# A transformer layer pair on one core: the last expert split into two token halves, and two stretches of VectorE and GpSimd work put in another order

## The diff under test

Three parts.

1. The last expert of the second half is run as 8 tiles of 256 tokens in place of 4 tiles of 512: first the four slices for tokens 0 to 255 of the half, then the four for tokens 256 to 511, each pass into its own PSUM bank. The sum of the first pass (`last_sum(0)`, tiles 4 and 5) stands on PE behind `down` of the fifth of these eight tiles, and three `down` follow it. On DVE the last `gated` is `gated_last(0)` and `gated_last(1)`, with the first residual between them. The two steps `ve = var + eps` at this place go from DVE to GpSimd (`inv_std`, two instructions in place of one).
2. In the prologue, DVE takes the reciprocal of chunk 1 by itself (`inverse_sums`), copies out chunk 0's weights, and then does chunk 1's product. `prep_evac(0)` goes behind `wt_evac(1)`. The low part of the first expert's W1 is split: 256 columns on DVE ahead of `wt_evac(1)` (counter `w1_split_d`), 256 on GpSimd between `inv_rms(0)` and `inv_rms(1)`.
3. The maximum over partitions is reduced in two parts: columns of two of the three spreads first, the third from another bank by itself; the product with the constant takes the larger of the two. One of the filler calls goes from 3 to 2, and one of 1 stands between the second spread and the transposes.

```diff
+        FULL = 2 * E * FT - FT
+        TILES = FULL + 2 * FT
...
+        def tokens_of(n):
+            return slice(0, HT) if n < FULL else slice(0, HT // 2) if n < FULL + FT else slice(HT // 2, HT)
...
+            def inv_std(n, t0, t1):
+                eng.wait_ge(s["ve_ready"], n)
+                step(eng.tensor_scalar(ve[:, t0:t1], mv[:, t0:t1, 1], 1.0, EPS, ALU.mult, ALU.add))
+                eng.tensor_tensor(rstd[:, t0:t1], ve[:, t0:t1], mhalf[:, t0:t1], ALU.pow).then_inc(s["rstd_ready"], 1)
...
             fold_rows(0)
             inv_rms(0)
+            eng.wait_ge(s["whi_ready"], 1)
+            half = slice(F // 2, F)
+            eng.tensor_tensor(w1lo[:, 0, half], raw[:, 0, half], w1hi[:, 0, half].bitcast(F32), ALU.subtract).then_inc(s["w1_split"], 1)
             inv_rms(1)
...
-            inv_root(11, 4, 6)
-            inv_root(12, 6, 8)
+            inv_std(11, 4, 6)
+            inv_std(12, 6, 8)
...
-                mm(dst, wh, hhi[:, n % 4, :], ft == 0, False)
-                mm(dst, wh, hlo[:, n % 4, :], False, False)
-                mm(dst, wl, hhi[:, n % 4, :], False, ft == FT - 1).then_inc(s["down_done"], 1)
+                mm(dst, wh, hhi[:, n % 4, c], ft == 0, False)
+                mm(dst, wh, hlo[:, n % 4, c], False, False)
+                mm(dst, wl, hhi[:, n % 4, c], False, ft == FT - 1).then_inc(s["down_done"], 1)
+
+            def last_sum(part):
+                if part == 0:
+                    eng.wait_ge(s["y_done"], adds(2 * E - 2))
+                    eng.wait_ge(s["x3_ready"], B)
+                for j in range(2):
+                    t = 2 * part + j
+                    mm(ps[:, ACCB[part] + j, 0:P], acc[:, t * P:(t + 1) * P], ident[:], True, False)
+                eng.wait_ge(s["y_mul"], 2 * E + part)
+                for j in range(2):
+                    t = 2 * part + j
+                    last = mm(ps[:, ACCB[part] + j, 0:P], ytmp[:, (2 * E - 1) % 2, t * P:(t + 1) * P], ident[:], False, True)
+                last.then_inc(s["acct_ready"], 1)
...
+                if n == TILES - 1:
+                    last_sum(0)
             for n in range(TILES - LAG, TILES):
                 down(n)
...
+            last_sum(1)
...
-            keep_running(3, 3)
+            keep_running(2, 3)
+            eng.wait_ge(s["xmx_ready"], 2)
+            spread(ps[:, XMB, P:2 * P], xmx[:, 1:2]).then_inc(s["xmxa_ready"], 1)
+            keep_running(1, 3)
             normalised_transposes(3, 6, 8)
-            eng.wait_ge(s["xmx_ready"], 2)
-            spread(ps[:, XMB, P:2 * P], xmx[:, 1:2])
             eng.wait_ge(s["xmx_ready"], 3)
-            spread(ps[:, XMB, 2 * P:3 * P], xmx[:, 2:3]).then_inc(s["xmxa_ready"], 1)
+            spread(ps[:, XQB[1], 2 * P:3 * P], xmx[:, 2:3]).then_inc(s["xmxb_ready"], 1)
...
             weights(0)
-            probabilities(1)
+            sums = inverse_sums(1)
             wt_evac(0)
+            probabilities(1, sums)
             combined(1)
+            eng.wait_ge(s["whi_ready"], 1)
+            half = slice(0, F // 2)
+            eng.tensor_tensor(w1lo[:, 0, half], raw[:, 0, half], w1hi[:, 0, half].bitcast(F32), ALU.subtract).then_inc(s["w1_split_d"], 1)
+            wt_evac(1)
             prep_evac(0)
-            wt_evac(1)
-            eng.wait_ge(s["whi_ready"], 1)
-            eng.tensor_tensor(w1lo[:, 0, :], raw[:, 0, 0:F], w1hi[:, 0, :].bitcast(F32), ALU.subtract).then_inc(s["w1_split"], 1)
...
+                if n == FULL + FT + LAG - 1:
+                    gated_last(0)
...
-            gated(2 * E - 1)
             eng.wait_ge(s["row_added"], 3)
...
+            residual2(0)
+            gated_last(1)
+            stats2(0)
+            residual2(1)
+            stats2(1)
...
-            after(step(eng.tensor_reduce(xmxa[:], ps[:, XMB, 0:3 * P], AX, ALU.max)))
-            after(step(eng.tensor_tensor(sx[:], xmxa[:], sig127[:, 0:1], ALU.mult)))
+            step(eng.tensor_reduce(xmxa[:], ps[:, XMB, 0:2 * P], AX, ALU.max))
+            eng.wait_ge(s["xmxb_ready"], 1)
+            after(step(eng.tensor_reduce(xmxb[:], ps[:, XQB[1], 2 * P:3 * P], AX, ALU.max)))
+            after(step(eng.scalar_tensor_tensor(sx[:], xmxb[:], xmxa[:], sig127[:, 0:1], ALU.max, ALU.mult)))
```

More of the change, by code:

```diff
@@ L185, in build @@
         xmxa = sb("xmxa", [P, 1])
+        xmxb = sb("xmxb", [P, 1])
         sx = sb("sx", [P, 1])
@@ L643, in _ @@
                     eng.wait_ge(s["down_done"], n - 3)
-                eng.activation(hhi[:, n % 4, :], ps[:, UPB[n % 3], :], ACT.Relu).then_inc(s["hi_ready"], 1)
+                c = tokens_of(n)
+                eng.activation(hhi[:, n % 4, c], ps[:, UPB[n % 3], c], ACT.Relu).then_inc(s["hi_ready"], 1)
                 if n == 1:
@@ L985, in up @@
                 wh, wl = w1hi[:, e, ft * P:(ft + 1) * P], w1lo[:, e, ft * P:(ft + 1) * P]
-                t = slice(half * HT, (half + 1) * HT)
-                dst = ps[:, UPB[n % 3], :]
+                c = tokens_of(n)
+                t = slice(half * HT + c.start, half * HT + c.stop)
+                dst = ps[:, UPB[n % 3], c]
                 mm(dst, wh, xhi[:, t], True, False)
@@ L995, in down @@
                 half, e, ft = tile_of(n)
-                k = half * E + e
+                k = half * E + e + (n >= FULL + FT)
+                c = tokens_of(n)
                 if ft == 0:
@@ L1296, in gated, with gated_last @@
                     eng.wait_ge(s["y_done"], adds(k - 2))
-                for t in (slice(0, HT),) if k < 2 * E - 1 else (slice(0, HT // 2), slice(HT // 2, HT)):
-                    eng.scalar_tensor_tensor(acc[:, t] if e == 0 else ytmp[:, k % 2, t], ps[:, YB[k], t], b2T[:, e:e + 1],
-                                             G[:, k % 3, t], ALU.add, ALU.mult).then_inc(s["y_mul"], 1)
+                eng.scalar_tensor_tensor(acc[:] if e == 0 else ytmp[:, k % 2, :], ps[:, YB[k], :], b2T[:, e:e + 1],
+                                         G[:, k % 3, :], ALU.add, ALU.mult).then_inc(s["y_mul"], 1)
+            def gated_last(part):
+                k = 2 * E - 1
+                c = tokens_of(FULL + FT * part)
+                eng.wait_ge(s[f"g_loaded{k % 3}"], 16 * (k // 3 + 1))
+                eng.wait_ge(s["down_done"], FULL + FT * (part + 1))
+                eng.wait_ge(s["y_done"], adds(k - 2))
+                eng.scalar_tensor_tensor(ytmp[:, k % 2, c], ps[:, YB[k + part], c], b2T[:, E - 1:E], G[:, k % 3, c],
+                                         ALU.add, ALU.mult).then_inc(s["y_mul"], 1)
             def add_y(k):
```

55 lines of the change are left out of this document (30 added, 25 removed).

## The program it belongs to

```python
x = x + tanh(g_xattn[0]) * xattn0(layernorm(x), ctx, ctx, ...)  # 2 heads, difference of two softmaxes
x = x + tanh(g_ffn[0])   * experts(layernorm(x), ...)           # 8 experts, F = 512, gates by top-p 0.8
x = x + tanh(g_xattn[1]) * xattn1(layernorm(x), ctx, mask, ...) # 16 heads
x = x + tanh(g_ffn[1])   * ffn1(layernorm(x), ...)              # both operands rounded to 255 levels
...
# experts: every expert is computed for every token, and weighted by its gate
h = relu(x @ W1[e] + b1[e]);  y = h @ W2[e] + b2[e];  out = sum_e gate[t, e] * y[e, t]
# ffn1: one scale for the whole activation
scale = sigmoid(clip) * max(abs(x)) / 127;  xq = clip(round(x / scale)) * scale
```

## Baseline

| | |
|---|---|
| median of 3 runs | 171.95 us (171.52 to 173.4) |
| the profiled execution | 172.18 us, its span from the first to the last instruction 170.4 us |
| PE busy | 157.6 us (92% of the span) |
| DVE busy | 130.4 us (76%) |
| ACT busy | 104.3 us (61%) |
| POOL busy | 63.0 us (37%) |
| granted TensorE clock | 1.00 of full speed throughout |

### One profiled run, no edit

One profiled execution on the slowest core, in us unless ns is written; L12 is line 12 of the kernel. 1 busy time (PEld: TensorE's weight loads), 2 busy tenths in 40 slices (PEclk: granted clock), 3 DMA queues, 4 the chain that ended last, 5 costly groups with the idle time before them and its releaser, 6 DMA issues.

```text
span 170.4 us, 2664 instructions
## 1 busy us (share of the span) xinstructions
PE 157.6 (92%) x854; PEld 126.8 (74%) x854; DVE 130.4 (76%) x320; ACT 104.3 (61%) x291; POOL 63.0 (37%) x75
## 2 busy tenths in 40 slices
PE   5998889999999989999999999999999999878882
PEld 5696777768887857778878877688887989757860
DVE  2666878995784699995797879887964676879892
ACT  3367688767957657758466348999335252349161
POOL 3221678577166988242000163030070322304300
PEclk9999999999999999999999999999999999999999
DMA  5899206614776332100000611010101000000004
GB/s 146 224 327 337 97 30 240 237 47 147 168 283 229 95 153 62 37 28 0 2 2 10 187 58 51 10 61 0 67 23 38 0 0 4 2 0 0 0 4 123
DMA packets 8324, 15.04 MB, mean 88 GB/s; under 512 B 1091, under 2 KB 3299, under 8 KB 8310
## 3 DMA queue, kind: packets, MB, share of 16 engines
q1 hardware_dynamic: 7830, 14.62, 26.5%
q10 hardware_dynamic: 480, 0.25, 0.5%
HBM read 14.29 MB, written 0.57 MB: 87 GB/s over the span
## 4 chain that ended last, share of the span: by engine, by line
PE 53%; DVE 21%; ACT 8%; DMA 7%; POOL 5%; issue 3%; SPq 1%; DVEq 0%; ACTq 0%
PE ps L743 48%; PE ps L740 5%; DVE hlo L1375 4%; DMA raw<-in_experts 4%; ACT hhi L644 2%; DMA early_sb<-in_early 2%; POOL raw L375 1%; DVE xn L1180 1%; DVE stats L1170 1%; DVE xs L1234 1%; ACT raw L508 1%; DVE dif L1267 1%; POOL w2lo L384 1%; DMA gates_dram<-xT 1%; ACT ytmp L713 1%
## 5 line engine op out<-in xcount | busy, mean ns | idle before, releaser
L1375 DVE SCALAR_TENSOR_TENSOR hlo<-ps,hhi 128x512 fp32r<-128x512 f32 x64 | 43.8, 686 | 19.9 <-ACT hhi L644 19.5
L644 ACT ACTIVATE hhi<-ps 128x512 fp32r<-128x512 f32 x64 | 37.9, 598 | 31.4 <-PE ps L743 30.7
L743 PE MATMUL ps<-xhi,w1hi 128*128 128x512 f32 x64 | 30.2, 471 | 0.9 <-DVE hlo L1375 0.7
L743 PE MATMUL ps<-hlo,w2hi 128*128 128x512 f32 x64 | 25.3, 396 | 0.0
L743 PE MATMUL ps<-hhi,w2lo 128*128 128x512 f32 x64 | 25.2, 394 | 0.0
L743 PE MATMUL ps<-xhi,w1lo 128*128 128x512 f32 x64 | 25.1, 393 | 0.0
L743 PE MATMUL ps<-hhi,w2hi 128*128 128x512 f32 x64 | 25.1, 393 | 0.0
L743 PE MATMUL ps<-xlo,w1hi 128*128 128x512 f32 x64 | 25.1, 392 | 0.0
L363 POOL TENSOR_TENSOR rstd<-ve,mhalf 128x2 f32<-128x2 f32 (+1 forms) x12 | 8.9, 740 | 38.2 <-DVE ve L1175 38.2
L743 PEld LDWEIGHTS ps<-xhi,w1hi 128*128 128x128 f32 x64 | 12.1, 188 | 5.4 <-issue 2.5
L743 PEld LDWEIGHTS ps<-ident 128*128 128x128 f32 x104 | 14.4, 208 | 2.2 <-POOL ident L389 1.7
(11 more groups left out here) (192 smaller groups left out, 298.5 us busy)
## 6 DMA issues: line engine op xcount, KB each, us to landing
G<-gates_dram SPq DMA_DIRECT2D x16, 256.0 KB, 3.7
raw<-in_experts SPq DMA_DIRECT2D x7, 512.0 KB, 5.0
w1r<-in_experts SPq DMA_DIRECT2D x8, 256.0 KB, 4.1
l1w<-in_l1w SPq DMA_DIRECT2D x4, 512.0 KB, 7.6
l1w<-in_ffnw SPq DMA_DIRECT2D x1, 560.0 KB, 3.2
raw<-in_experts SPq DMA_DIRECT2D x2, 256.0 KB, 6.2
early_sb<-in_early SPq DMA_DIRECT2D x1, 333.0 KB, 3.3
xs<-in_x SPq DMA_DIRECT2D x2, 128.0 KB, 2.7
```

Source lines behind the costliest of these rows:

```text
L644: eng.activation(hhi[:, n % 4, :], ps[:, UPB[n % 3], :], ACT.Relu).then_inc(s["hi_ready"], 1)
L743: return eng.matmul(dst, lhsT, rhs, start=start, stop=stop)
L1375: eng.scalar_tensor_tensor(hlo[:, n % 4, :], ps[:, UPB[n % 3], :], 0.0, hhi[:, n % 4, :].bitcast(F32), ALU.max, ALU.subtract).then_inc(s[" ...
```

## Timing with the edit

New time over old: 0.9948, so faster.

The changed kernel takes 171.07 us (median of 22 runs, 170.09 to 173.3) beside 172.06 us for the kernel before on the same chip (22 runs). The ratio is 0.9948 with a 95% interval of 0.9924 to 0.9972: about 0.9 us faster, and within the 1% that a measurement of this kernel can tell from no change. The profiled execution took 172.02 us with a span of 170.3.

What follows compares the result with a forecast made beforehand. PE bounds the last expert, a line of single steps, mostly DVE's, what follows. 0.30 + 0.40 - 0.10 + 0.32 = 0.92 us off the profiled 172.18 gives 171.26, as median 171.0; eight in ten 170.2 to 172.1.

Steps and rivals of the forecast that it cites:

- The earlier copy: Prologue: DVE's copy of chunk 0's weights, ahead of the product, starts PE's next step 0.45 us earlier (0.34 to 0.49).
- GpSimd's half of w1lo: Prologue: 256 columns on GpSimd, 0.74 us, hold DVE's second residual until 18.98; the prologue gains 0.3 us.
- rival (b): Prologue and tail: gains eaten by GpSimd or a transfer, a slow first tensor_scalar and late residual; 171.6 us, chance 0.17.
- The pitch of 256 columns: Last expert on PE: 48 passes every 0.12 us take 5.76 us, 0.22 more than 24 passes of 512 columns.
- (c): Last expert: weight loads bound PE at a pitch of 0.188 us, 3.26 us more, 174.2 us; chance 0.05.
- (d): Last expert: weight loads do not overlap passes, 0.304 us a pass, 8.8 us more, 179.8 us; chance 0.01.
- Behind the last `down`: From the last `down` to the second normalisation: 3.72 us instead of 5.22, gain 0.40 after PE's extra 0.88 and 0.22.
- GpSimd's first tensor_scalar at 0.52: Behind the last expert: this step may cost 0.52 us, since none ran there for long; 0.1 us subtracted.
- The maximum: From the second normalisation's end to the first scaled value: about 1.75 us instead of 2.07, gain 0.32 (0.1 to 0.45).
- Carried whole?: From the first expert tile to the end: the prologue's 0.3 us is carried whole; lower bound 0.
- a sign that I had named for being wrong: Behind the prologue: its 0.3 us being gone by the 60th microsecond would show the forecast wrong.
- rival (a): Last expert: passes of 256 columns run at 0.11 us, the whole gains 1.4 to 1.6, 170.4 us; chance 0.18.

Runs made afterwards that it cites:

- e4_whole: The changed kernel once more, without an edit; median 170.78 us, ratio 0.9967 to the kernel before.
- e11_whole_again: The changed kernel once more, without an edit, for a comparison on one chip; median 172.33 us, ratio 0.9965 to the kernel before.
- e6_sum_late: The changed kernel with the sum of the first 256 tokens put behind all `down` passes of the last expert again; median 171.54 us.
- e7_load5_second: The changed kernel with SyncE issuing expert 5's loads behind the first of three gate loads, not the third; median 171.12 us, ratio 0.9938.
- e10_load5_again: The changed kernel with expert 5's loads issued behind the first gate load, run a second time on another chip; median 172.00 us, ratio 0.9955.

## Review

### Why the prediction was right, point by point

The forecast was 171.0 us, the median is 171.07. The sum of terms was 0.92 us; the medians differ by 0.99, at full clock by 1.0 to 1.3, and by the stretches of before and after it is 0.33 + 0.04 + 0.33 + 0.25 = 0.95. That the median hit to 0.07 us is in part luck: the two other groups of executions of the same kernel, e4_whole and e11_whole_again, have medians of 170.78 and 172.33 us, and the latter, in which the clock fell in 7 of 12 executions, lies outside the 170.2 to 172.1 that I gave eight chances in ten. The stretches ahead of the fall do not hang on the clock, and they came near the forecast: 0.37 for the prologue's 0.30, 0.33 for the last expert's 0.40 - 0.10, 0.25 for the maximum's 0.32.

- **The earlier copy**, 0.45, measured 0.35 to 0.5. The mechanism is as written: the copy starts when PE's transposes are done and not behind DVE's product. Between the profiles of before and after the first attend moved by 0.33 only, since the products ahead of it came 0.17 later in after.
- **GpSimd's half of w1lo.** I let it hold the second residual until 18.98 and so took 0.3 for the whole prologue. It came at 18.82: the half took its 0.73, but the squares from ACT ended later still. From the first attend to the first up the way is 0.04 shorter, where I had it 0.13 longer. The wait was real in the code and nothing in time, and with it fell the prologue's part of rival (b).
- **The pitch of 256 columns**, 0.12, measured 0.12 (seven steps from 142.66 to 143.50). From the last expert's first pass to the end of its last `down` it is 8.99 us instead of 7.88, 1.11 more where 0.88 + 0.22 = 1.10 was predicted. Rivals (c) and (d) needed 0.188 and 0.304. The rule behind (d), from the Trainium skill (TensorE: Matmul & The Clock Gate, Part 3: Packing small matmuls — row/col tiling, "What overlaps and what doesn't"), by which a weight load overlaps running matmuls only in another row group, does not hold here: loads recorded at 0.19 us on all 128 rows lie beside passes that come every 0.12.
- **Behind the last `down`**, 3.72, measured 3.78. e6_sum_late shows that this is the early sum's doing.
- **GpSimd's first tensor_scalar at 0.52**, for which I subtracted 0.1: wrong, and wrong in its reason. Both took 0.19. I had read the 0.52 of the earlier trace rows as a first use after a long time. By the rows the cause is a neighbour: in after the same step takes 0.52 beside DVE's addition of two tiles in SBUF, ends 0.05 us behind it, and takes 0.19 without it. The same 0.52 with the same 0.05 stands in e4_whole, e7_load5_second and e10_load5_again.

```profile
57.46 1.16 DVE L1348 TENSOR_TENSOR acc<-acc,ytmp 128x512 f32<-128x512 f32 x1
...
58.15 0.52 POOL L384 TENSOR_SCALAR ms<-ss 128x2 f32<-128x2 f32 x1
...
60.74 0.19 POOL L384 TENSOR_SCALAR ms<-ss 128x2 f32<-128x2 f32 x1
```

- **The maximum**, 0.32, measured 0.26 in after (1.81 us behind the second normalisation where I had 1.75) and 0.20 alone. The third spread's two passes and the way to DVE take 149.20 - 148.67 = 0.53 us; I had 0.43 for them.
- **Carried whole?** Yes, as far as a scatter of 0.4 us lets one see: but for long issues on SyncE the way from the first `up` to the last expert is 110.3 to 110.7 us, with the old prologue and the new. In the profile of after, though, a sign that I had named for being wrong did come: the gain was gone by the 60th microsecond. The step at 57.74 in the earlier trace rows starts at 58.15 there, behind the issue of 1.89 us; in e4_whole it starts at 57.09.

So single terms were off by 0.06 to 0.17 us, with signs that mostly cancelled, which is luck too. The forecast's first doubt, rival (a), did not come: the passes of 256 columns ran at 0.12. What the sum lacked is the end: in e11_whole_again the falling clock lies between a median of 170.58 at full clock and one of 172.33 over all executions, more than any term here.

### What to carry to other kernels

When a change is worth less than a kernel's scatter, cut the profile at marks that both kernels have and compare the stretches: they repeated to 0.03 us here where whole times moved by one or two us. When one and the same instruction has two durations in a trace, look at what the neighbouring engine does at that moment before taking it for a start-up cost, above all DVE with two operands from SBUF beside GpSimd. And where PE waits in a late, thin part of a kernel, look at the granted clock of many executions and not of the profiled one alone.
